# Normalising and transposing the tokens two batches ahead, in another slot of the attention loop

## What was changed

The tokens of batch b+2 are normalised by GpSimd right behind the second layer norm of batch b-1, and "xT" of batch b+2 is the task at (14, 0) of batch b, where before "xT" of batch b+1 was the task at (0, 0). Batch 0 still does "xT" of batch 1 at (0, 0) as well. "q", "k" and "v" of batch b+1 keep their slots. The rest of the diff rewrites the bookkeeping of the tasks' order for this. Cut to its core:

```diff
-    TASKS = {
-        (0, 0): "xT", (0, 2): "max1", (1, 0): "q", (2, 0): "k", (3, 0): "o0", (4, 0): "o1", (4, 2): "max2",
-        (5, 0): "attnT", (6, 0): "proj", (8, 0): "v", (8, 2): "max3", (10, 0): "x1T", (11, 0): "router",
-        (12, 1): "max0", (15, 0): "combT",
-    }
+    def schedule(b):
+
+        plan = {(0, 2): ("max1", b), (4, 2): ("max2", b), (8, 2): ("max3", b), (12, 1): ("max0", b + 1),
+                (3, 0): ("o0", b - 1), (4, 0): ("o1", b - 1), (5, 0): ("attnT", b - 1), (6, 0): ("proj", b - 1),
+                (8, 0): ("v", b + 1), (10, 0): ("x1T", b - 1), (11, 0): ("router", b - 1), (14, 0): ("xT", b + 2),
+                (15, 0): ("combT", b - 1)}
+        if b == 0:
+            plan.update({(0, 0): ("xT", 1), (1, 0): ("q", 1), (2, 0): ("k", 1)})
+        else:
+            plan.update({(1, 0): ("q", b + 1), (2, 0): ("k", b + 1)})
+        return {at: task for at, task in sorted(plan.items()) if 0 <= task[1] < B}
...
             def body(b, par, first, last):
-                if not last:
-                    normalise1(b + 1)
+                if first:
+                    normalise1(1)
                 split_max(b, 1)
...
                 if not first:
                     ln_factors(b - 1, mv2[:], ve2[:], negmean2[:], rstd2[:], shift2[:], "ln2")
                     normalise2(b - 1)
+                if b + 2 < B:
+                    normalise1(b + 2)
...
+            before = "max0", 0
+
             def body(b, par, first, last):
-                mine = tasks(first, last)
-                before = None
-
                 def turn(at):
 
                     nonlocal before
-                    name = TASKS.get(at)
-                    if name not in mine:
+                    name, of = schedule(b).get(at, (None, None))
+                    if name is None:
                         return
-                    if before is None:
-
-                        free(b, "max0")
-                        if not first:
-                            pe.wait_ge(s["combT_ready"], b)
-                    else:
-                        free(owner(b, before), before)
-                    of = owner(b, name)
-                    task(of, par if of is b else 1 - par, name)
-                    before = name
+                    free(before[1], before[0])
+                    task(of, of % 2, name)
+                    before = name, of
```

More of the change, by code:

```diff
@@ L50, in adaln_block, with misc_use @@
     LOADS = 2
-    TASKS = {
-        (0, 0): "xT", (0, 2): "max1", (1, 0): "q", (2, 0): "k", (3, 0): "o0", (4, 0): "o1", (4, 2): "max2",
-        (5, 0): "attnT", (6, 0): "proj", (8, 0): "v", (8, 2): "max3", (10, 0): "x1T", (11, 0): "router",
-        (12, 1): "max0", (15, 0): "combT",
-    }
+    def schedule(b):
[8 more added lines that the diff above has]
+        return {at: task for at, task in sorted(plan.items()) if 0 <= task[1] < B}
     PROJECT = ("xT", "q", "k", "v")
-    NEXT = PROJECT + ("max0",)
     OUTPUT = ("o0", "o1", "attnT", "proj", "x1T", "router", "combT")
[L63 to L79, removed]
-        if not first:
-            base = base + len(tasks(True, False)) + (b - 1) * len(tasks(False, False))
-        return base + tasks(first, last).index(name)
+    BEFORE = PROJECT + ("max0",)
+    TURNS = [(b, at) for b in range(B) for at in schedule(b)]
+    def misc_use(b, at):
+        return len(BEFORE) + TURNS.index((b, at))
     def tail_use(n):
-        return len(BEFORE) + len(tasks(True, False)) + (B - 2) * len(tasks(False, False)) \
-            + len(tasks(False, True)) + n
+        return len(BEFORE) + len(TURNS) + n
     TAIL = OUTPUT
@@ L729, in _ @@
                     middle_part(0, k_parts[:, K_MID, :], k_rest, "k_rest_ready", "k_mid")
-                evacuate(misc_use(0, None, None, name), 0, 0, name)
+                evacuate(BEFORE.index(name), 0, 0, name)
                 if name.startswith("max"):
@@ L733, in _ @@
                     place_max(0, 0, int(name[3:]))
-            MIDDLE_Q, MIDDLE_K, ROUTER_EXP = (2, 0), (3, 0), (12, 0)
+            ROUTER_EXP = (12, 0)
             STORE_MAX = {(1, 0): 1, (5, 0): 2, (9, 0): 3, (13, 0): 0}
@@ L740, in body @@
             def body(b, par, first, last):
+                middle_q, middle_k = (2, 0), (3, 0)
                 for t in range(SLOTS):
@@ L750, in body @@
                                 save_o(b - 1, 1 - par, NO - 1)
-                        if at == MIDDLE_Q and not last:
+                        if at == middle_q and not last:
                             middle_part(b + 1, q_parts[:, Q_MID, :], q_rest, "q_rest_ready", "q_mid")
-                        if at == MIDDLE_K and not last:
+                        if at == middle_k and not last:
                             middle_part(b + 1, k_parts[:, K_MID, :], k_rest, "k_rest_ready", "k_mid")
@@ L770, in body @@
                             evacuate(None, b - 1, 1 - par, "router")
-                        name = TASKS.get(at)
-                        if name in tasks(first, last) and name != "router" and not (last and name in ("x1T", "combT")):
-                            of = owner(b, name)
-                            evacuate(misc_use(b, first, last, name), of, 1 - par if of is not b else par, name)
+                        name, of = schedule(b).get(at, (None, None))
+                        if name not in (None, "router") and not (last and name in ("x1T", "combT")):
+                            evacuate(misc_use(b, at), of, of % 2, name)
             over_batches(act, body)
@@ L984, in _ @@
                     row_max(0, 0, t, j)
-            REST = {(1, 2): "q", (2, 2): "k"}
+            LN2_STATS = {(6, 1): (0, 1), (7, 0): (2, 3), (7, 1): (4,)}
             SPLIT_DOWN, FIRST_BLOCK = (11, 0), (14, 1)
-            LN2_STATS = {(6, 1): (0, 1), (7, 0): (2, 3), (7, 1): (4,)}
             ROUTE = {(12, 1): softmax_sum, (13, 0): sort, (13, 1): pick, (14, 0): denominator}
             def body(b, par, first, last):
+                rest = {(1, 2): "q", (2, 2): "k"}
                 for t in range(SLOTS):
@@ L999, in body @@
                                 row_max(b + 1, 1 - par, t + AHEAD - SLOTS, j)
-                            if (t, j) in REST and not last:
-                                evacuate(None, b + 1, 1 - par, REST[t, j])
+                            if (t, j) in rest and not last:
+                                evacuate(None, b + 1, 1 - par, rest[t, j])
                         at = (t, half)
@@ L1015, in body @@
                         if last and name in ("x1T", "combT"):
[L1016 to L1019, removed]
+                            drain_task(misc_use(b, at), b - 1, name)
+                        if name not in (None, "q", "k"):
+                            evacuate(misc_use(b, at), of, of % 2, name)
             dve.wait_ge(s["top_const"], 1)
```

## The computation

```python
mod = (_silu(L0_c) @ L0_wmod).reshape(L0_c.shape[0], 6, 1, -1)
sa, ca, ga, sb, cb, gb = (mod[:, 0], mod[:, 1], mod[:, 2], mod[:, 3], mod[:, 4], mod[:, 5])
h = _layernorm(x, axis=-1) * (1 + ca) + sa
...
qkv = jnp.einsum('bnc,ce->bne', x, w_qkv)          # here x is h
attn = jnp.einsum('bhnd,bhmd->bhnm', q, k) / scale
attn = jax.nn.softmax(attn, axis=-1)
out = jnp.einsum('bhnm,bhmd->bhnd', attn, v)
...
x = x + ga * _L0_attn_ref(h, L0_attn_w_qkv, L0_attn_w_out)
h = _layernorm(x, axis=-1) * (1 + cb) + sb
x = x + gb * _L0_ffn_ref(h, ...)                   # softmax router, top 2 of 8 experts, silu(g) * u
```

## Where the time went without the edit

| | |
|---|---|
| time, median of 3 runs | 655.14 us (653.71 to 657.55) |
| the profiled execution's own time | 654.47 us |
| its span | 652.8 us |
| TensorE (PE) busy | 601.1 us, 92% |
| VectorE (DVE) busy | 548.4 us, 84% |
| ScalarE (ACT) busy | 440.2 us, 67% |
| GpSimd (POOL) busy | 267.9 us, 41% |
| row maxima, L850 | 321.7 us, 512 instructions of 682 ns |
| exponentials, L645 | 273.3 us, 512 instructions of 598 ns |
| chain that ended last | PE 47%, DVE 20%, POOL 15%, ACT 8%, issue 7% |

### One profiled run, no edit

One profiled execution on the slowest core, in us unless ns is written; L12 is line 12 of the kernel. 1 busy time (PEld: TensorE's weight loads), 2 busy tenths in 40 slices (PEclk: granted clock), 3 DMA queues, 4 the chain that ended last, 5 costly groups with the idle time before them and its releaser, 6 DMA issues.

```text
span 652.8 us, 10459 instructions
## 1 busy us (share of the span) xinstructions
PE 601.1 (92%) x3349; PEld 277.6 (43%) x3349; DVE 548.4 (84%) x1039; ACT 440.2 (67%) x837; POOL 267.9 (41%) x384
## 2 busy tenths in 40 slices
PE   4299999999999999999999999897999999999995
PEld 3112222332322322322322322236777777777773
DVE  3698889999999999999999999528788888888884
ACT  1207878879788788888878878774655555555552
POOL 4431112222222222222222212436576776776763
PEclk9757999999999999999999999999899999999998
DMA  7712703403404303404304401173244445444401
GB/s 190 174 64 52 223 4 87 144 19 84 148 20 97 135 20 92 141 20 98 133 21 99 133 20 47 47 204 104 98 131 153 132 135 154 134 132 152 136 19 33
DMA packets 49094, 65.77 MB, mean 101 GB/s; under 512 B 9544, under 2 KB 30544, under 8 KB 49040
## 3 DMA queue, kind: packets, MB, share of 16 engines
q1 hardware_dynamic: 46416, 64.32, 34.1%
q10 hardware_dynamic: 2624, 0.79, 0.5%
HBM read 47.26 MB, written 17.83 MB: 100 GB/s over the span
## 4 chain that ended last, share of the span: by engine, by line
PE 47%; DVE 20%; POOL 15%; ACT 8%; issue 7%; DMA 1%; SPq 1%; POOLq 0%; DVEq 0%; ACTq 0%
PE o_acc L1198 16%; PE s_row L1171 14%; POOL hid_lo L601 11%; DVE negmax L850 8%; DVE probs L1060 7%; PE s_col L1184 7%; ACT probs L645 3%; ACT hid_hi L786 3%; POOL h_lo L607 2%; PE misc L1136 1%; PE misc L1152 1%; PE misc L1122 1%; PE misc L1119 1%; DVE probs L1050 1%; SPq L306 1%
## 5 line engine op out<-in xcount | busy, mean ns | idle before, releaser
L850 DVE TENSOR_REDUCE negmax<-s_row 128x1 f32<-128x512 f32 x512 | 321.7, 682 | 32.1 <-PE s_row L1171 30.7
L645 ACT ACTIVATE probs<-s_col 128x512 f32<-128x512 f32 x512 | 273.3, 598 | 67.1 <-PE s_col L1184 64.1
L1171 PE MATMUL s_row<-k_stack,q_stack 64*128 64x512 bf16 x512 | 140.8, 402 | 23.2 <-DMA k_stack<-k_scr 10.9
L601 POOL TENSOR_TENSOR hid_lo<-probs,hid_hi 128x512 fp32r<-128x512 f32 x87 | 128.8, 1497 | 62.5 <-ACT hid_hi L786 62.5
L1198 PE MATMUL o_acc<-probs,v_aug 128*32 128x512 f32 x1024 | 136.4, 605 | 0.0
L1184 PE MATMUL s_col<-q_stack,k_stack 64*128 64x512 bf16 x512 | 127.4, 380 | 3.3 <-ACT probs L645 2.7
L786 ACT ACTIVATE hid_hi<-probs 128x512 fp32r<-128x512 f32 x88 | 55.7, 633 | 85.7 <-DVE probs L1060 85.7
L1171 PEld LDWEIGHTS s_row<-k_stack,q_stack 64*128 64x128 bf16 x512 | 35.4, 93 | 176.9 <-DVE negmax L850 133.7
L1060 DVE TENSOR_TENSOR probs<-probs,q_stack 128x512 f32<-128x512 f32 x56 | 61.9, 1106 | 15.4 <-POOL hid_lo L601 14.3
L509 POOL CAST negmax_parts<-negmax 128x16 bf16<-128x16 f32 x32 | 6.3, 198 | 166.1 <-DVE negmax L850 166.1
L1050 DVE TENSOR_TENSOR probs<-probs,s_col 128x512 f32<-128x512 f32 x88 | 59.5, 677 | 2.9 <-ACT probs L806 1.6
(11 more groups left out here) (138 smaller groups left out, 684.0 us busy)
## 6 DMA issues: line engine op xcount, KB each, us to landing
q_scr<-q_parts SPq DMA_DIRECT2D x48, 128.0 KB, 2.4
k_scr<-k_parts SPq DMA_DIRECT2D x48, 128.0 KB, 2.4
q_stack<-q_scr SPq DMA_DIRECT2D x8, 768.0 KB, 6.5
k_stack<-k_scr SPq DMA_DIRECT2D x8, 768.0 KB, 7.8
q_stack<-combT_scr SPq DMA_DIRECT2D x24, 256.0 KB, 3.4
k_stack<-combT_scr SPq DMA_DIRECT2D x16, 224.0 KB, 3.0
q_stack<-combT_scr SPq DMA_DIRECT2D x16, 192.0 KB, 2.8
q_stack<-combT_scr SPq DMA_DIRECT2D x16, 160.0 KB, 2.5
```

Source lines behind the costliest of these rows:

```text
L601: nc.gpsimd.tensor_tensor(hid_lo[k % HIDDEN][:], weighed[(par + k) % 2], hid_hi[k % HIDDEN][:], ALU.subtract).then_inc(s["hid_split"], 1)
L645: nc.scalar.activation(probs[t % 2][:, j, :], s_col[score_bank("col", u)][:], ACT.Exp, scale=INV_SCALE).then_inc(s["exp_done"], 1)
L850: nc.vector.tensor_reduce(negmax[n % 2][:, j, qc:qc + 1], s_row[score_bank("row", u)][:], AX.X, ALU.max, negate=True).then_inc(s["row_max" ...
L1171: nc.tensor.matmul(s_row[score_bank("row", u)][:], q_stack[par][at:at + KS, head // 2, P * qc:P * (qc + 1)], k_stack[par][at:at + KS, head ...
```

## Forecast, written ahead of the run

VectorE was taken to set the pace in attention, busy 45.37 of 48.80 us per batch. Gain 0.4 us less cost 0.15 us, over six batches, is 1.5 us: from 655.1 to 653.6 us, range 650.8 to 656.4 us.

## Measured

The kernel needs nearly the same time, 0.29% less.

| | before | after |
|---|---|---|
| median of 20 runs each | 654.66 us (651.50 to 657.55) | 652.56 us (651.34 to 655.29) |
| ratio | | 0.9971, 95% interval 0.9961 to 0.9980 |
| profiled execution, own time | 654.47 us | 652.63 us |
| its span | 652.8 us | 651.0 us |
| TensorE, VectorE, ScalarE, GpSimd busy | 601.1, 548.4, 440.2, 267.9 us | 601.4, 547.9, 440.7, 267.2 us |

The account below looks back on a forecast made before the run.

Parts of the forecast that it names:

- The sum: Slot 0 and 1 gain less slot 14 cost: 0.25 us per batch, times six 1.5 us, or 0.2%.
- Within 0.5%: Whole kernel: time changes by no more than 0.5% either way, chance 0.64; faster beyond that 0.25, slower 0.11.
- That ScalarE's read-out was the cost and not the transposes: Slots 0 and 1: ScalarE is full; without the 0.78 us read-out it reaches its exponentials earlier, so VectorE starves less.
- The gain per batch: VectorE's idle 0.39 us ahead of slot 1 and 0.48 us ahead of its second tile pair shrink by half, some 0.4 us.
- The price in slot 14: VectorE is full there (2.95 of 3.00 us), so row scores delayed by the transposes cost an estimated 0.15 us per batch.
- That GpSimd is not in the path: Attention part: GpSimd's normalising moves too, but GpSimd is busy only 13.23 of 48.80 us per batch, so it does not matter.
- The way to the other side: Slot 14 transposes delay row scores by most of 0.66 us, slots 0 and 1 return only 0.3 us: 0.35 us lost per batch.

## Review

### Why the prediction was right, and where it was not

The main cause of the measured gain: in slot 0 of each of six batches, ScalarE read out the transposed tokens (0.78 us) in a stretch in which it went from one instruction to the next, and it carried the delay into slot 1. There the third column score, which shares its bank with the second, waited 0.36 us for the exponential before it, the row scores behind it on TensorE came late, and VectorE lost 0.19 us in slot 1 and 0.07 us in slot 2. With the read-out gone from slot 0 a batch takes 48.36 instead of 48.61 us. With a spare ScalarE instruction of 0.81 us alone put back there, the batch took 48.64 us and the kernel 654.78 us, a ratio of 1.0001 to the kernel before.

- The sum, 0.25 us a batch, six times, 1.5 us: 0.253 us a batch and 1.52 us in the traces of the six batches. The predicted time of 653.6 us, for a fall of 1.5 us, stands beside medians of 652.56 us (20 runs, a fall of 2.1 us by the medians and 1.9 us by the ratio) and 653.08 us (12 more, a fall of 1.3 us by the ratio). About 0.5 us of the distance from 653.6 to 652.56 us is the starting point: the kernel before has a median of 654.66 us over 20 runs, and the prediction started from 655.1 us. Within 0.5% was the likeliest case, and it is what came.
- That ScalarE's read-out was the cost and not the transposes: right. With the four transposes alone put back into slot 0, the batches stayed at 48.35 to 48.37 us.
- The gain per batch, 0.4 us as half of two idle stretches of VectorE (0.39 and 0.48 us): this term missed in place and size. Neither stretch moved. Both are still 0.39 and 0.48 us. The first lies behind the weighing on TensorE, which starts 1.29 us into slot 0 before and 1.28 us after. The second does not hang on ScalarE or on the read-out of q: the third row score of slot 1 shares its bank with the second and waits for the row maximum just before it, which ends 1.29 us into the slot with and without the change. The gain was 0.19 us later in slot 1, among its last three row maxima (2.07 to 1.88 us), and 0.07 us in slot 2: 0.25 us instead of 0.4.
- The price in slot 14, 0.15 us since VectorE is full there: this term missed too, it was nothing (2.69 us with and without the work). The 2.95 of 3.00 us came from a window that took in part of the router's selection; in the exact slot VectorE was busy for 2.54 of 2.69 us. While VectorE worked on the router's selection, scores lay ready for it, and TensorE, which had idled for 0.57 us, did most of the 0.66 us of transposes in that time. The two errors, 0.15 us too much on each side, cancelled; that the sum was better than its terms was luck.
- That GpSimd is not in the path: right. With its normalising alone moved, the batch took 48.61 us, as before.
- The way to the other side, 657.2 us by held-up row scores in slot 14: a row score was held up, by 0.59 of the 0.66 us, but it was in its bank well before VectorE came to it, and the next one was on time.

The profiler's ends of matmuls must be read with care here: the Trainium skill, "Perfetto Trace Analysis", section "Summary: the profiler window per engine type", says that TensorE's reported end is an estimate. The trace agrees in that slot 0, where PE is shown as busy for 2.87 of 2.87 us before the change, stayed 2.87 us long when 0.66 us of its work left, and PE is still shown as busy for 2.73 us; I therefore took the lengths of the slots from VectorE's starts.

### What to carry to other kernels

Where several in-order engines hand tiles around, a small job costs only where its delay reaches the engine that sets the pace. Look for the place where that engine has inputs lying ready while the other engine would only wait for it: work of the other engine that takes the place of such a wait was free here, both beside the router's selection in slot 14 and in slot 0. Look also for the tile that must take the bank of the tile just before it: there a delay is passed on at once. An idle stretch near the job is no measure of the gain: follow the wait that the job makes on its own engine (here exponential, column score, weighing, next row score) to the instruction that starts late, and count that delay. Where a change is worth 0.3% and single runs scatter by 1%, the length of a stage that repeats, read between the same instructions in two traces, tells more than the times do.

### What the runs showed of the hardware that was not expected

Twenty-four more transposes and their weight loads on TensorE, free where they ran, moved the loading of a block of instructions that falls into the last batch, where none of them runs: it came 16.9 to 17.0 us into the last batch instead of 18.5 to 18.7 us. The block of 16,384 bytes kept a DMA queue's engine for 0.93 to 0.99 us, the last four packets of a 12 KB store began as it ended, the store landed in 3.9 to 4.1 instead of 2.5 to 2.7 us, and a slot grew from 3.51 to 4.03 to 4.17 us. That the block and the four packets were on the same DMA engine is inferred from their times, in three traces of three; the traces as read here don't name the engine, and no run moved the block by other means. The spare instruction on ScalarE moved blocks of another instruction queue instead (q14, from 4.25 to 0.84 us into the last batch) and did no harm.

The Trainium skill, "Runtime: NRT & Kernel Launch", section "Instruction fetch mechanics", says that an engine's instructions are refilled in blocks of 16 KiB by DMA, and that crossing a boundary is mostly hidden. The block size agrees with this trace's 16,384 bytes on one instruction queue; on the other (q14) the larger packets are of 8,192 bytes. What the block cost the engine whose instructions it holds was not measured. For the small store beside it the cost was not hidden: the slot that waited for the store was 0.52 to 0.66 us longer.

The granted clock of TensorE differed between executions in the experts' part: in six of the eight traces it fell to its lower level (1.2 GHz) for 3.4 us, starting between 455.7 and 457.2 us, and fell again between 643.5 and 644.9 us; in the other two it did neither. These two took 235.5 and 235.6 us from the end of the last row maximum to the end of the program, the six 236.9 to 237.6 us. The difference is about as large as the whole gain of the change. What made the clock fall in some executions and not in others no run here shows.
